# Value batches of six and seven key tiles in turn, a reordered end of preparation, and eight unread matmuls in the tail

**Profile.** One profiled execution on the slowest core, in us unless ns is written; L12 is line 12 of the kernel. 1 busy time (PEld: TensorE's weight loads), 2 busy tenths in 40 slices (PEclk: granted clock), 3 DMA queues, 4 the chain that ended last, 5 costly groups with the idle time before them and its releaser, 6 DMA issues.

```text
span 443.7 us, 7232 instructions; the slowest of 8 cores (441.2 to 443.7 us)
## 1 busy us (share of the span) xinstructions
PE 399.5 (90%) x2717; PEld 248.0 (56%) x2717; DVE 367.1 (83%) x407; ACT 323.7 (73%) x479; POOL 174.1 (39%) x126
## 2 busy tenths in 40 slices
PE   3989979766399999999999999999999999999885
PEld 2545434525366666566665656668874555555454
DVE  1784999999798899999999999996479988887334
ACT  2558999979987979797979797850345777776533
POOL 0010069585768166666666666680030000000000
PEclk9999989888599999999999999998899999999968
DMA  7576200243050001010101010399228992000000
GB/s 178 129 209 205 89 0 0 57 86 75 5 146 11 1 1 49 1 47 1 49 3 47 1 49 1 104 156 157 40 62 136 132 227 37 1 2 2 0 1 27
DMA packets 23008, 28.03 MB, mean 63 GB/s; under 512 B 7938, under 2 KB 18531, under 8 KB 22564
## 3 DMA queue, kind: packets, MB, share of 16 engines
q1 hardware_dynamic: 21628, 26.57, 26.9%
q0 software_dynamic: 144, 0.82, 1.1%
q10 hardware_dynamic: 1200, 0.14, 0.2%
HBM read 23.41 MB, written 4.12 MB: 62 GB/s over the span
## 4 chain that ended last, share of the span: by engine, by line
PE 50%; DVE 16%; issue 14%; ACT 12%; DMA 4%; POOL 2%; SPq 0%; DVEq 0%; ACTq 0%; POOLq 0%
PE tiled_ps L1484 9%; DVE weighted L1772 8%; PE pv_ps L1623 6%; PE max_ps L1554 5%; PE exp_ps L1589 5%; PE sum_ps L1501 4%; PE in_ps L302 4%; PE out_ps L1522 4%; DVE h L1795 3%; PE v_ps L1535 2%; DMA w_in<-in_WinT 2%; DMA scratch_kd<-kpart 1%; PE h_ps L1515 1%; DMA ident<-in_ident 1%; PE z_ps L346 1%
## 5 line engine op out<-in xcount | busy, mean ns | idle before, releaser
L1772 DVE TENSOR_TENSOR weighted<-tiled_ps,duT 128x1024 f32<-128x1024 f32 x112 | 130.0, 1210 | 7.0 <-PE tiled_ps L1484 6.9
L1484 PEld LDWEIGHTS tiled_ps<-ident,decay 128*128 128x128 f32 x888 | 96.9, 142 | 47.7 <-ACT decay L1313 32.8
L1313 ACT ACTIVATE decay<-S,A 128x896 f32<-128x896 f32 x120 | 114.5, 1036 | 2.1 <-DVE duT L863 2.1
L1484 PE MATMUL tiled_ps<-ident,decay 128*128 128x128 f32 x888 | 110.9, 277 | 0.8 <-DVE duT L863 0.8
L1358 ACT ACTIVATE PT<-exp_ps 128x512 f32<-128x512 f32 (+1 forms) x104 | 56.3, 595 | 25.8 <-PE exp_ps L1589 25.2
L1810 DVE TENSOR_REDUCE half<-max_ps 128x1 f32<-128x802 f32 x64 | 61.2, 989 | 10.4 <-PE max_ps L1554 10.1
L1501 PE MATMUL sum_ps<-weighted,Bm 128*2 128x512 f32 x448 | 58.3, 592 | 4.4 <-DVE weighted L1772 4.4
L1402 POOL TENSOR_TENSOR hC<-h,C_spread 128x512 f32<-128x512 f32 x26 | 30.9, 1189 | 57.6 <-DVE h L1795 57.6
L1795 DVE TENSOR_TENSOR_SCAN h<-dA,dBu 128x514 f32<-128x514 f32 x32 | 44.4, 1390 | 1.0
L1391 POOL TENSOR_TENSOR dBu<-du_own,B_spread 128x1024 f32<-128x1024 f32 x16 | 38.3, 2396 | 1.1 <-DMA B_spread<-scratch_bcd 1.1
L1589 PE MATMUL exp_ps<-Qg,Kg 102*128 102x256 bf16 (+1 forms) x208 | 33.7, 273 | 0.7 <-DVE Qg L1824 0.7
(11 more groups left out here) (205 smaller groups left out, 579.4 us busy)
## 6 DMA issues: line engine op xcount, KB each, us to landing
Kg<-scratch_kd SPq DMA_DIRECT2D x24, 200.1 KB
scratch_kd<-kpart SPq DMA_DIRECT2D x6, 384.0 KB, 4.6
B_spread<-scratch_bcd SPq DMA_DIRECT2D x8, 256.0 KB, 3.9
xT<-in_xT_before SPq DMA_DIRECT2D x4, 451.0 KB, 8.1
C_spread<-scratch_bcd SPq DMA_DIRECT2D x7, 256.0 KB, 3.6
mask_first<-in_mask SPq DMA_DIRECT2D x1, 1601.0 KB, 13.4
ctx<-in_ctxT SPq DMA_DIRECT2D x3, 512.0 KB, 11.4
pos_all<-in_kpos SPq DMA_DIRECT2D x1, 800.5 KB, 7.8
```

Of the source, the lines that this page charges most:

```text
L1313: act.activation(E[:, q % EB, d, :], S[:, d, p * SW:(p + 1) * SW], ACT.Exp, scale=A[:, d, n:n + 1]).then_inc(s["exp_done"], 1)
L1484: mm = pe.transpose(tiled[p % TB][:, j, d * P:(d + 1) * P], E[:, (SPANS * n + b * SPANS // NB) % EB, d, at:at + P], keep["ident"][:])
L1772: dve.tensor_tensor(W[:, p % WB], tiled[p % TB][:], duT[:, 2 * i:2 * i + 2, :], ALU.mult).then_inc(s["mult_done"], 1)
```

**Timings so far.**

| what | value |
|---|---|
| time before, median of 3 runs | 443.98 us (443.61 to 444.5) |
| profiled execution, its own time | 445.45 us |
| its span on the slowest core (core 0) | 443.7 us (all cores 441.2 to 443.7) |
| PE / DVE / ACT / POOL busy | 90% / 83% / 73% / 39% |
| mean granted TensorE clock, core 0 | 0.956 |
| PE, DVE and ACT busy of 200 to 240 us (pairs of blocks) | 38.53, 38.77, 33.83 us of 40 |
| PE, DVE and ACT busy of 338 to 400 us (attention) | 61.79, 52.73, 43.79 us of 62 |
| PE busy 109.1 to 117.6 us; granted clock there, and 117.6 to 122.6 | 0.06 us of 8.5; 0.72, 0.50 |
| ACT_TABLE_LOAD between 108 and 117 us | 4, of 1.28 us each (at 108.12, 111.13, 113.11, 115.48) |
| TensorE's waits around the last sums (from 419.56, 420.95 and 423.03 us) | 0.72, 1.38, 0.50 us |
| granted clock 419.6 to 422.3, 422.3 to 424.3, 424.3 to 430.2, 430.2 to 432.8 | 1.00, 0.81, 0.50, 0.97 |

**Computes.**

```python
delta = softplus(dt_lr @ W_dt.T + dt_bias)          # log and exp in preparation
dA = exp(einsum('bld,dn->lbdn', delta, A)); dBu = einsum('bld,bln,bld->lbdn', delta, Bp, u)
h = dA_t * h + dBu_t                                # recurrence over all rows
x = layernorm(x + ((hs . Cp + D_skip * u) * silu(gate)) @ W_out.T)
scores = Q @ K.T * scale + bias; m = max(scores); e = exp(scores - m)
out = (e / (1 + sum(e))) @ V                        # "values"
x = layernorm(x + out @ W_o.T)
x = layernorm(x + tanh(x @ wo.T + c_final @ uo.T + bo))
```

**Modification.** Three parts. In preparation, ScalarE takes `logarithm(4)` and `logarithm(0)` ahead of the first exponentials of the decays and `keys_part(7, 1)` two decays earlier; TensorE and VectorE are reordered to match. In attention, even pairs of heads (0, 2, 4, 6) take 7 of their 13 tiles in their own batches and leave 6, odd ones take 6 and leave 7; before, each took 7 and left 6. In the tail, `hold(n)` issues n matmuls of 128x128 by 128x256 in f32 whose output nobody reads, eight in all.

```diff
@@ -456,10 +456,10 @@
             transpose_du((3,))
             keys_less(7, 0)
             transpose_du((4, 5, 6, 7))
-            first_tiles()
-            transpose_du((8,))
             pe.wait_ge(keep["flag_set"], 1)
             keep["zeros"] = pe.value_load(keep["flag"][0:1, 0:1], min_val=0, max_val=1)
+            transpose_du((8,))
+            first_tiles()
             keys_less(7, 1)
             transpose_du((9, 10, 11, 12, 13))
 
@@ -657,15 +657,15 @@
             keys_part(5, 2)
             duT_out((4,))
             keys_part(6, 2)
+            duT_out((5,))
+            logarithm(4)
+            duT_out((6,))
+            logarithm(0)
             first_decays(0, (2,))
-            duT_out((5,))
             first_decays(0, (3,))
-            duT_out((6,))
-            logarithm(4)
             first_decays(1, (0,))
-            logarithm(0)
+            keys_part(7, 1)
             first_decays(1, (1,))
-            keys_part(7, 1)
             first_decays(1, (2, 3))
             keys_part(7, 2)
             second_decays((0, 1, 2, 3))
@@ -849,10 +849,11 @@
             sums(3, (0,))
             lost(4)
             sums(3, (1, 2, 3))
-            late_duT(dve, (7, 8))
+            late_duT(dve, (7,))
             deltas(4)
-            sums(4, (0, 1, 2, 3))
-            late_duT(dve, (9, 10, 11, 12))
+            sums(4, (0, 1, 2))
+            sums(4, (3,))
+            late_duT(dve, (8, 9, 10, 11, 12))
 
         def late_duT(dve, blks):
 
@@ -1146,11 +1147,12 @@
 
         def batch(u, b):
 
-            old, new = (PV_LAST if u == U - 1 else PV_MID)[b]
+            old, new = (PV_LAST if u == U - 1 else PV_ODD if u % 2 else PV_EVEN)[b]
             old, new = [(u - 1, i) for i in old if u], [(u, i) for i in new]
             return [x for both in zip_longest(old, new) for x in both if x]
 
-        PV_MID = (((7, 8), (0, 1)), ((9, 10), (2, 3, 4)), ((11, 12), (5, 6)))
+        PV_ODD = (((7, 8), (0, 1)), ((9, 10), (2, 3)), ((11, 12), (4, 5)))
+        PV_EVEN = (((6, 7), (0, 1)), ((8, 9, 10), (2, 3, 4)), ((11, 12), (5, 6)))
         PV_LAST = (((7, 8, 9), (0, 1)), ((10, 11, 12), (2, 3, 4)), ((), (5, 6)), ((), (7, 8)), ((), (9, 10)),
                    ((), (11,)), ((), (12,)))
         STEPS = ["MMMMMMMMMMEMEEMEEMEMEEMVMMVMEMEVMEMEEM"] + ["EMEEMEEMVMEMEEEMVMEMEEEMV"] * (U - 3) + [
@@ -1607,6 +1609,8 @@
                 def out_proj(g):
 
                     for t in range(LT):
+                        if g == G - 1:
+                            hold(3 if t == 0 else 1)
                         pe.wait_ge(s["on_done"], g + 1 + (t if g == G - 1 else 0))
                         mm = pe.matmul(o_ps[t], X[:, g, t * P:(t + 1) * P], keep["wo"][:, g, :], start=False,
                                        stop=(g == G - 1), skip_group_check=True)
@@ -1660,8 +1664,14 @@
                             head_sum(0)
                             head_sum(1)
                     assert k == RING, k
+                    hold(1)
                     head_sum(G - 1)
                     out_proj(G - 1)
+
+                def hold(n):
+
+                    for _ in range(n):
+                        pe.matmul(pB[2][:, 0, :], keep["ident"][:], x1[:, 0, :], start=True, stop=True)
 
                 def feed_forward():
 
@@ -1670,6 +1680,7 @@
                     pe.wait_ge(s["on_done"], G - 1 + LT)
                     for t in range(LT):
                         pe.matmul(h_ps[t][:, 0:D], onerow[:], keep["bo"][:], start=True, stop=False, skip_group_check=True)
+                    hold(3)
                     for k in range(DK):
                         for t in range(LT):
                             pe.wait_ge(s["x2_done"], t + 1)
```

**Effect.** Change in run time: -1.0%.

In runs side by side the kernel takes 0.9896 of the time before (95% interval 0.9855 to 0.9938): about 439.4 us beside 444.0, 4.6 us less.

What follows compares the result with a forecast made beforehand. The prediction saw limits in preparation's waits for ScalarE, a nearly always busy TensorE in the values, and its clock falling to 0.50 in the tail. Gains of 2.0 + 1.3 + 1.8 = 5.1 us gave 438.9 us, range 437.0 to 442.0.

Steps and rivals of the forecast that it cites:

- Preparation, forecast 2.0 us: End of preparation: reordering brings the key part 2.6 us earlier, of which 2.0 us arrives at the pairs of blocks.
- two waits: End of preparation: step sizes expected at about 109.5 instead of 111.14 us, key part at about 115 instead of 117.60.
- Values, forecast 1.3 us: Attention's values: no tile stays without partner, so net three slots of 0.43 us fall away on a busy TensorE.
- Tail, forecast 1.8 us: Tail: unread matmuls in TensorE's waits keep its clock up, saving 1.8 us in projections, gate matmuls and transposes.
- The worry that the clock would fall all the same: Tail: eight unread matmuls exposed at half clock cost 4.9 us, preparation's gain lost: 447.6 us; slower given chance 0.04.

Runs made afterwards that it cites:

- second comparison: The whole change again, run on one chip with its three parts each alone, against the kernel before: ratio 0.9880, 5.3 us less.

**Why the prediction was right, and where its terms were off.**

I had forecast 438.9 us (437.0 to 442.0) by three gains of 2.0, 1.3 and 1.8 us. The change took 4.6 us off 444.0, to about 439.4, and 5.3 us in a second comparison. The main cause is all three parts, each in its own stage: alone, preparation's new order gave 2.6 us, the eight unread matmuls 1.9 and the even batches of values 1.1, and within their intervals they add up.

**Preparation, forecast 2.0 us, in the traces 2.8.** I took two waits for what sets the end of preparation: VectorE's for the logarithm of piece 4 and TensorE's for ScalarE's part of key unit 7. I expected them to end 1.6 and 2.6 us earlier, and kept 0.6 us back because the last transposes run at clock 0.50 and partly wait for the key part. The two waits were right: counted from the last Relu of piece 4, on the median core, VectorE's step sizes start at 11.23 us instead of 12.69, and TensorE takes up the key part at 17.01 instead of 19.16. The mis-sized term was what comes behind: the first weighing moved by 2.83 us, not by less than the key part's 2.15 but by more. From the end of the running sums to the first weighing it took 5.12 us before, and in 2.0 of them VectorE stood waiting ahead of its four copies and between them (slowest core, the two longest waits):

```profile
118.82 0.75 DVE L863 TENSOR_SCALAR duT<-in_ps,live 128x512 f32<-128x512 f32 x1 [1.35 <-PE in_ps L380]
120.04 0.75 DVE L863 TENSOR_SCALAR duT<-in_ps,live 128x512 f32<-128x512 f32 x1 [0.47 <-PE in_ps L380]
```

Afterwards it takes 3.53 us with five copies in it. The sums themselves end 1.5 us sooner after the last Relu (17.56 us instead of 19.03), for the logarithm stands ahead of two decays and a copy. A window of 2 us on the slowest core (length, busy us of PE, PEld, DVE, ACT, POOL, granted clock, DMA share, GB/s), before and then after:

```profile
118.00:120.00 2.00, 1.86 (x9) 1.49 (x8) 0.75 (x1) 2.00 (x5) 1.92 (x2) 0.50 0.13 17
```

```profile
118.00:120.00 2.00, 2.00 (x17) 2.00 (x17) 1.87 (x3) 2.00 (x3) 1.92 (x2) 0.82 0.18 25
```

Before, TensorE had stood idle for 8.4 us ahead of these transposes, and on seven of eight cores the clock was 0.50 until 122 to 124 us. Now the first tiles run just ahead of them, and the clock is back at 1.00 between 115 and 120 us. But the clock is the smaller part of it. On core 7 of the trace after it came back only at 119.4 us, just ahead of the first weighing, and the copies still follow each other closely:

```profile
115.34 0.73 DVE L864 TENSOR_SCALAR duT<-z_ps,live 128x512 f32<-128x512 f32 x1
116.21 1.60 DVE L864 TENSOR_SCALAR duT<-in_ps,live 128x512 f32<-128x512 f32 x2
117.91 1.60 DVE L864 TENSOR_SCALAR duT<-z_ps,live 128x512 f32<-128x512 f32 x2
119.60 1.23 DVE L1783 TENSOR_TENSOR weighted<-tiled_ps,duT 128x1024 f32<-128x1024 f32 x1
```

From the sums to the weighing this core took 4.18 us and core 6, in the same case, 3.98, against 5.12 before at the same clock; the six cores whose clock came back sooner took 3.2 to 3.7. So of the 1.6 us gained behind the sums about 1.0 is the order's: VectorE has block 8's copy to do while TensorE transposes the next ones, and the key part is there 0.43 us ahead of the sums' end instead of 0.12 behind it. About 0.6 goes with the clock; that the first tiles are what brings it back was not tried by itself. The prediction took the slow transposes for a loss that stays, though VectorE hardly waits for them in the new order. The Trainium skill, "TensorE: Matmul & The Clock Gate", Part 1, says that the throttled clock is the default and that activity releases it; the trace agrees in that the clock before was at 0.50 at the end of the idle stretch and at 1.00 again behind the transposes. I had not reckoned that the orders of the engines need each other: with ScalarE's order alone the kernel took 3.4 us more than before.

The two spared table loads cost 1.28 us each, as rows show (one at 112.43 after, where three stood between 111 and 117 us before). The Trainium skill, "ScalarE: Activation LUTs", section "Table sets: the hidden batching unit", advises grouping activations by table set; the trace agrees in that both logarithms now share one load.

**Values, forecast 1.3 us, measured 0.93.** A batch of 2+3 tiles takes 1.50 us and one of 2+2 takes 1.07, so I had counted 0.43 us for each slot of the batches that falls away, and three such slots, one for each odd pair of heads. The count was right, the price was not: each odd pair gains 0.31 us instead of 0.43. Its middle batch is 0.43 us shorter, but the maxima's row then catches up with GpSimd. TensorE's transposes of that row and the last of GpSimd's four small steps ahead of it, before and then after:

```profile
372.05 0.21 POOL L1189 TENSOR_TENSOR mcols<-mrest,mcols 128x4 f32<-128x4 f32 x1
...
372.73 0.60 PE L1564 MATMUL max_ps<-ident,mcols 128*128 128x128 f32 x4
```

```profile
367.31 0.20 POOL L1191 TENSOR_TENSOR mcols<-mrest,mcols 128x4 f32<-128x4 f32 x1
...
367.66 0.63 PE L1566 MATMUL max_ps<-ident,mcols 128*128 128x128 f32 x4
```

Before, GpSimd had ended at 372.26, long ahead of the transposes at 372.73. After, it ends at 367.51 and they start at 367.66, 0.31 us behind the scores before them (367.35) where it was 0.21. The remaining 0.12 us of each slot goes this way, as these rows are read; no run took GpSimd's steps earlier to test it. A term measured as the length of an instruction batch was entered as time of the loop.

**Tail, forecast 1.8 us, in the traces 2.7 on the median core.** I expected that TensorE's waits around the last sums (0.72, 1.38 and 0.50 us) let its clock fall, and that unread matmuls in these waits keep it up. The mechanism was right: with the eight of them the clock is at 1.00 throughout, and sixteen gate matmuls take 3.72 us instead of 4.79; with the last three left out it fell again on seven of eight cores, and the tail took 21.39 us instead of 19.99. But I took the size from the slowest core, whose tail was the shortest of all: 21.74 us there, 22.66 on the median. The gates of another core before the change:

```profile
425.46 6.04 PE L1682 MATMUL gate_ps<-x2T,ffn_w 128*128 128x256 f32 x16
```

They took 6.04 us. On the slowest core the term is right: 21.74 to 19.99 is 1.75 us. The worry that the clock would fall all the same, and the unread matmuls stand exposed, did not come true: the tail took 19.98 to 20.01 us on all 24 cores traced with the eight of them. I had put that case at 8 x 0.61 = 4.9 us, and this was too small: the row of 1.22 us from which 0.61 was taken is one projection, which the trace shows as two instructions (x2), and not two projections, and each unread matmul is two such instructions as well.

**The sum.** The three stages' medians give 2.83 + 0.93 + 2.67 = 6.4 us, more than the 4.6 and 5.3 us timed. The time is that of the slowest core, and within a trace the cores differ by 3 to 5 us at the start of the last part of preparation; on the slowest cores of the two traces the three terms are 2.6, 0.9 and 1.75, together 5.3. Their spans differ by more, 6.8 us, mostly because the clock of 0.81 in the trace before cost that core another 2.7 us. Over all executions of the second comparison the mean span of the eight cores fell from 441.7 us to 438.6 with preparation alone, to 440.5 with the values alone and to 439.0 with the unread matmuls alone, which makes 6.9 us, and to 436.2 with all three, which is 5.5 in four executions. So the parts alone show more on the mean core than on the slowest, and how much of the rest is the spread of the starts was not isolated. That the total came so near the forecast is in part luck: by the traces of the median core the sum of my terms was 1.3 us too small, one term being too large and two too small, and the slowest core shows about that much less.

**What to carry to other kernels.**

Ahead of a stretch that TensorE leads at half clock, look at what it did before: here unread matmuls that fill the waits, and end before the awaited data comes, kept the clock up; check that the last wait is filled too. When one engine's list of instructions is reordered, check the lists of the engines that it waits for and that wait for it: an engine that waits for its next item leaves a later one standing that is ready, as VectorE did for 8.48 us with ScalarE's order alone. Where one engine follows another's slow work, give it something else of its own to do meanwhile. Size a term from all cores, and a shortened batch by the distance between batches, not by its own length.

**What the runs showed of the hardware that was not expected.**

- With the last three unread matmuls left out, one wait of 1.0 us, behind six nearly full microseconds at clock 1.00, was followed by 0.50 for some 3 us on seven cores and by nothing on the eighth, with the same instructions.
- With the eight unread matmuls the tail took 19.98 to 20.01 us on every core; without them 21.7 to 23.3 us in four traces. The spread goes with how long the clock stayed at 0.50: before the change some 7 us on the three cores with 21.7 to 21.8 us, some 10 us on the five with 22.6 to 23.0.
- The granted clock was 0.81 on cores 0 to 3 from about 304 to 320 us in one execution, and on cores 4 to 7 from about 306.5 to 311, and not in the seven other traces over the same work. In two of those, one core each was at 0.50 for some 3 us after TensorE had waited 1.9 and 2.0 us there.
